# Rank loop of a graph network's sort: one product for two lookups, one sum for a group of four columns

## The diff under test

For each pair of columns one `tensor_tensor` multiplies both lookups with both one-hot rows, once both key sums have been issued. The sum over the 128 entries is no longer made by the product's own accumulator: one `tensor_reduce` for each group adds up the products of its four columns, after a wait on the group's last `s_first`, and `vstep` makes DVE wait for it to end.

```diff
-                    if k == 0:
+                    if k == 1:
                         dve.wait_ge(s_look, u + 1)
-                    nc.vector.scalar_tensor_tensor(
-                        scr2[:, u % 2, k, :], LOOK[u % 2][:, k, 0:P], 1.0, B16[:, b, j, :], ALU.mult, ALU.mult,
-                        accum_out=first[:, s, j:j + 1])
-                    if k == 1:
+                        nc.vector.tensor_tensor(scr2[:, u % 2, :, :], LOOK[u % 2][:, :, 0:P],
+                                                B16[:, b, j - 1:j + 1, :], ALU.mult)
                         nc.vector.tensor_copy(more[:, q % 2, s * EG + j - 1:s * EG + j + 1, :],
                                               LOOK[u % 2][:, :, P:P + 3]).then_inc(s_first, 1)
+                dve.wait_ge(s_first, (g + 1) * (EG // 2))
+                vstep(nc.vector.tensor_reduce(first[:, s, :], scr2.rearrange("p n k e -> p (n k) e"), AX.X, ALU.add))
                 if g + 1 == ENDS[q]:
                     rows_vector(dve, q)
```

## The program it belongs to

```python
E, M = 3125, 50000                     # nodes; the edge list has 53125 entries
edge_index = jnp.stack([src, dst])
h = relu(layernorm(x))
x = x + L0(h, edge_index, edge_attr_8, ...)   # attention, 8 heads, softmax over the edges of a dst node
h = relu(layernorm(x))
x = x + L1(h, edge_index, ...)                # two layers, 4 heads, sums over the edges of a src node
...
out = jax.ops.segment_sum(msg, dst_e, num_segments=E)
```

## The kernel as it stood

| | before |
|---|---|
| time, median of 3 | 2736.86 us (2736.55 to 2738.3) |
| the profiled execution | 2734.6 us, span 2732.8 us |
| busy: PE, DVE, ACT, POOL | 1987.7, 1757.9, 1134.5, 1714.7 us |
| scatters (L663, POOL) | 416, 998 ns each, first at 86.55 us; usual distance of two starts 1.26 us |
| lookup product and sum (L520, DVE), 100 to 1000 us | 400 shown, 287 ns each, each with an accumulator read of 82 ns |
| product of 128x256 f32, one operand in PSUM (L975, DVE) | 417 ns each |
| last lookup product of the loop (L520) | 573.16 us |
| DVE's wait for the load of the sorted table (before L930) | 43.9 us, ends at 656.86 us |
| PE clock granted, 100 to 540 us | 0.50 of full speed |

### Its profile

The page is one execution under the profiler, slowest core; times in us unless marked ns, Lnnn a source line. Parts: engine busy times, 40 slices in busy tenths (PEclk is TensorE's granted clock), DMA queues, the critical chain, the costliest instruction groups (busy, mean ns, idle before and its releaser), DMA issues.

```text
span 2732.8 us, 37984 instructions
## 1 busy us (share of the span) xinstructions
PE 1987.7 (73%) x10636; PEld 1636.8 (60%) x10636; DVE 1757.9 (64%) x6156; ACT 1134.5 (42%) x3028; POOL 1714.7 (63%) x1755
## 2 busy tenths in 40 slices
PE   7788888851376657760996777898776777778885
PEld 5555555541344434430884777898774777777774
DVE  9777778781489887759984445445446454454445
ACT  8444444430055556540123444444443444443441
POOL 1477777776777777760001777777771777777770
PEclk9555555555578888775997777656776777776765
DMA  2000000012222222230002444444452444444442
GB/s 87 3 5 5 5 5 5 5 29 76 80 74 79 74 79 80 80 55 0 2 2 88 130 129 128 131 131 127 131 122 78 130 127 130 131 126 129 127 115 28
DMA packets 114113, 209.46 MB, mean 77 GB/s; under 512 B 46138, under 2 KB 57212, under 8 KB 113532
## 3 DMA queue, kind: packets, MB, share of 16 engines
q0 software_dynamic: 69632, 146.42, 19.6%
q1 hardware_dynamic: 44284, 60.61, 7.2%
HBM read 193.30 MB, written 13.60 MB: 76 GB/s over the span
## 4 chain that ended last, share of the span: by engine, by line
POOL 44%; PE 19%; issue 16%; DVE 15%; DMA 3%; ACT 3%; DVEq 0%; POOLq 0%; SPq 0%
POOL arena L1315 18%; POOL kv L1315 12%; POOL kv L921 12%; PE PS L605 5%; PE PS L1182 5%; DVE arena L444 2%; PE PS L582 2%; POOL sorted_d L663 2%; DVE arena L520 2%; DVE arena L514 1%; ACT arena L617 1%; PE PS L602 1%; DVE arena L439 1%; DMA kv<-kv_d,S 1%; PE PS L562 1%
## 5 line engine op out<-in xcount | busy, mean ns | idle before, releaser
L1315 POOL DMA_INDIRECT arena<-kv_d,S x528 | 513.5, 973 | 160.8 <-issue 159.9
L1315 POOL DMA_INDIRECT kv<-kv_d,S x352 | 343.2, 975 | 363.1 <-DMA kv_d<-arena 256.5
L1418 PE MATMUL PS<-work,R 128*128 128x128 f32 x1760 | 524.3, 394 | 25.8 <-DVE work L1350 25.2
L663 POOL DMA_INDIRECT sorted_d<-S,rows x416 | 415.2, 998 | 198.7 <-issue 119.9
L1409 PE MATMUL PS<-arena,work 128*128 x1760 | 369.2, 375 | 218.1 <-DVE work L1334 205.6
L921 POOL DMA_INDIRECT kv<-kv_d,S x440 | 427.6, 972 | 146.6 <-issue 124.3
L1409 PEld LDWEIGHTS PS<-arena,work 128*128 128x128 f32 x1760 | 318.5, 271 | 230.5 <-issue 230.0
L1418 PEld LDWEIGHTS PS<-work,R 128*128 128x128 f32 x1760 | 375.0, 263 | 42.2 <-issue 41.3
L1420 PEld LDWEIGHTS PS<-wts,R 128*128 128x128 f32 x1760 | 369.1, 259 | 0.0
L759 PE MATMUL PS<-kv,work 128*128 128x440 f16 x832 | 223.2, 426 | 142.8 <-DVE work L737 141.3
L1391 ACT ACTIVATE wts<-red 128x16 f32<-128x16 f32 x220 | 47.5, 216 | 638.2 <-DVE red L1342 638.2
(11 more groups left out here) (266 smaller groups left out, 3158.8 us busy)
## 6 DMA issues: line engine op xcount, KB each, us to landing
work<-segT_d SPq DMA_DIRECT2D x165, 256.0 KB, 3.4
kv<-kv_d,S POOLq DMA_INDIRECT x792, 2.5
arena<-kv_d,S POOLq DMA_INDIRECT x528, 2.8
sorted_d<-S,rows POOLq DMA_INDIRECT x416
kv_d<-arena SPq DMA_DIRECT2D x12, 512.0 KB, 2.9
sorted_d<-S SPq DMA_DIRECT2D x1, 2200.0 KB, 7.9
S<-sorted_d SPq DMA_DIRECT2D x1, 2040.0 KB, 8.6
work<-in_edge_attr_dram SPq DMA_DIRECT2D x1, 1660.0 KB
```

The lines of the kernel that those rows point to most:

```text
L663: gp.indirect_dma_start(out=sorted_d, out_offset=bass.IndirectOffsetOnAxis(ap=rows0[0:n, c:c + 1], axis=0), in_=S0[0:n, c, :], in_offset=N ...
L1315: gp.indirect_dma_start(out=ring[s][:, j, :], out_offset=None, in_=kv1_d[l], in_offset=bass.IndirectOffsetOnAxis(ap=S1[:, t, 1:2], axis=0) ...
L1418: nc.tensor.matmul(PS[:, ds(blocks[g % 3][j] * DM, DM)], R[:, s, j, :], vw[:, n % 3, j, :], start=False, stop=True, skip_group_check=True)
```

## Timing with the edit

The edit hardly moved the run time (+0.19%).

The kernel after takes 2742.65 us (median of 32 runs, 2736.82 to 2748.25) against 2736.99 us (32 runs) for the kernel before in the same sessions: ratio 1.0019, 95% interval 1.0014 to 1.0025, so 4 to 7 us slower.

The account below looks back on a forecast made before the run. POOL's scatters were taken to set the stage's end, so the longer DVE-PE loop costs only at the start: 2.6 us over 13 groups and perhaps half a microsecond of lookup waits; 2736.9 + 3 = 2740 us, range 2736 to 2745 us.

Parts of the forecast that it names:

- POOL's scatters set the end of the sort: In the sort stage: POOL busy from 144.40 to 645.88 us; the DVE-PE loop done at 573 us, 72 us ahead.
- the stretch from a lookup to the next one-hots: On DVE in the loop: from 1.09 us to some 1.3 us, about 0.2 us more a group.
- only the 13 groups before POOL falls behind count: At the loop's start, ahead of the rows POOL awaits at 144.40 us: 13 x 0.2 = 2.6 us added.
- The further half microsecond, for waits for lookups: At the start, before POOL falls behind: perhaps half a microsecond more of waits for lookups.
- the new products, with an input in PSUM, don't stretch scatters: DVE products beside POOL's scatters: a scatter that met a product with an operand in PSUM took 0.95 us.
- POOL's own pace of 20.2 us for sixteen columns: POOL's scatters after 144.40 us: 1.26 us from start to start, some 20.2 us for sixteen columns.
- the way to 2770 us: Strongest way to clearly slower: new products stretch some 70 scatters by 0.44 us each; slower by over 0.2% given 0.13.

## Afterwards

### Why the prediction was right, and what it lacked

The forecast was 2740 us, 3 us more than before, with nothing else changing the end; measured were 2742.65 us, +3.8 to +6.8 us by the interval. It was right in its direction, in its range (2736 to 2745 us) and in most of the mechanism, but about half of the loss came from a term that it put at nothing. The range was wide enough for that term; nothing in the sum stood for it. The chance of 0.83 went to a change within 0.2%, and the ratio of 1.0019 with its interval up to 1.0025 lies on that border.

- That POOL's scatters set the end of the sort, and the DVE-PE loop does not: right. With the change from group 13 on alone the loop ended 19.8 us later and the time was 2738.37 us against 2739.13. DVE's wait for the sorted table fell from 43.9 to 27.0 us and took the delay up.
- That the stretch from a lookup to the next one-hots grows from 1.09 us to some 1.3: it measured 1.24 us. Four groups with their row numbers went from 18.7 to 19.6 us, 0.23 a group where 0.2 was said. Part of it is an operation of the row numbers (a `tensor_scalar`, 128x16) that took 0.17 or 0.18 us in every such batch before and 0.38 or 0.39 in 13 of 23 after, each time until the scatter beside it was over.
- That only the 13 groups before POOL falls behind count, 13 x 0.2 = 2.6 us: right. The start of the 37th scatter, the one at which POOL last waits long for row numbers, moved 2.45 us, counted from the prefix sum ahead of the loop, and with the change in those groups alone 2.48 us. The further half microsecond, for waits for lookups, doesn't show in it.
- That the new products, with an input in PSUM, don't stretch scatters: right; none of the 19 scatters that started in one was longer than 0.97 us.
- The step that failed is the silent one, that POOL's own pace of 20.2 us for sixteen columns would stay what it was. The one-hot product that was already there, 128x512 with both inputs in SBUF, holds up a scatter that starts while it runs, by up to 0.5 us. A scatter alone takes 0.96 us. The longer loop shifted products and scatters against each other: nearly as many scatters began inside that product (44, before 49), but all 44 early enough to be held up, for 13.7 us in all, where before only 27 were, for 9.6 us. Other operations, most of them behind the loop, stretched the scatters by 1.6 us less than before, so from the 37th scatter to the last it is 2.4 us more (16.7 instead of 14.3). The prediction had the mechanism in hand, as the way to 2770 us, but looked only at whether the new products were of that kind.

So the measured outcome has two main causes of like size. The reduction of 512 elements (0.72 us) in the chain from lookup to one-hots outweighs the key sum and the second product that left it, worth 2.45 us over the first 13 groups. And scatters are stretched by 2.4 us more, net, because one-hot products with two SBUF inputs meet them at a worse moment; 2.0 us of it reach the last scatter. Together 4.45 us of the 4 to 7. That these two are the causes is shown from both sides: with the reduction issued behind the next group's one-hots, the same DVE work took 2733.48 us against 2739.13, 2 to 7 us less than the kernel before, since both terms shrank (the start came 1.2 us earlier than before, the stretches were 10.7 us instead of 14.3); with the one-hot products reading one input from PSUM the scatters were stretched by 3.8 us and not 16.7, and the kernel after took 2732.09 us against 2739.43 for the kernel before. What is left, about 1 us, is within the spread of single runs and stays open: behind the last scatter the profiled executions of these kernels took 2086 to 2096 us, with no code changed there. The second term by itself is seen in the traces and not in the times: with the change from group 13 on alone, its 2.2 us lie at the edge of an interval of -2.5 to +2.2 us.

This agrees with the Trainium skill, "SBUF — State Buffer", section "Who interferes with whom": a DVE instruction with two SBUF inputs contends with a GpSimd instruction that reads SBUF, and one with at most one SBUF input, outside the modes that use both ports, does not; a `tensor_reduce` never does on trn2. By that rule the new product and the reduction are harmless and the one-hot product is not, as the traces show with 0.96 against up to 1.47 us. The scatters beside the casts behind the loop, which read one SBUF input and cost 0.15 to 0.19 us, fit it only if those casts ran in such a mode; no trace here shows that.

### What to carry to other kernels

When an engine issues transfers back to back and is the bound, its pace is not a constant: look which instructions of the other engine its longer ones begin in, and whether a changed loop period will bring more of them together; a faster loop can fall into step with it and lose (with only the order of the sums changed, 4.5 us were won at the start and 8.3 lost behind it). Fewer, larger DVE instructions didn't help here, where the merged one moved into the chain between two engines; issued behind the next one-hots, off that chain, it cost nothing. A loop that feeds a slower engine counts only until that engine falls behind; count the iterations to there.

### What the runs showed of the hardware

The scatter waits for what is left of the product. With 0.54 us left at its start it took 1.36 us, with 0.40 left 1.24 us, 0.40 and 0.28 us above 0.96. So it went in all kernels with the product's inputs both in SBUF: what was left, less 0.11 to 0.14 us, and nothing to speak of when 0.14 us or less were left. A scatter already under way when the product began was not stretched: 57 cases before and 53 after, none above 0.98 us. Nor was one that began in a reduction, 44 with the reduction moved off the stretch and 48 in the kernel after with one SBUF input.

Of the small one-hot product (128x128, two SBUF inputs, 0.29 us) the two kernels say nothing: the 26 and 23 scatters that began in it alone did so in its last 0.14 us or in its first 0.02. With only the order changed, one began 0.13 us into it, 0.07 us ahead of the 128x512 product, and took 1.58 us, as if held through both:

```profile
393.70 0.27 DVE L439 TENSOR_TENSOR arena<-iota,arena 128x128 f16<-128x128 f16 x1
393.83 1.58 POOL L663 DMA_INDIRECT sorted_d<-S,rows  x1 [0.31 <-issue]
393.90 0.67 DVE L444 TENSOR_TENSOR arena<-iota,arena 128x512 f16<-128x512 f16 x1
```

A single SBUF input is no guarantee. Behind the loop, in the kernel before, a scatter beside a cast lost 0.15 us (0.29 us of the cast were left):

```profile
589.74 0.38 DVE L677 CAST arena<-arena 128x416 f16<-128x416 int32 x1
589.83 1.11 POOL L663 DMA_INDIRECT sorted_d<-S,rows  x1 [0.30 <-issue]
```

The wait goes the other way too. In the kernel after a `tensor_scalar` that took 0.17 or 0.18 us before was held to the end of the scatter that was under way (322.87 + 0.39 = 323.26, 322.32 + 0.96 = 323.28):

```profile
322.32 0.96 POOL L663 DMA_INDIRECT sorted_d<-S,rows  x1 [0.30 <-issue]
...
322.87 0.39 DVE L538 TENSOR_SCALAR arena<-arena 128x16 f32<-128x16 f32 x1
```

Reading the 128x512 product's first input from PSUM, in f32 and not f16, left its duration at 0.68 us.

The length of a stretch can close the gap between two periods: three scatters at 1.26 us and one stretch of 0.28 us were the 4.07 us of a loop whose only bound was PE, and so most one-hot products of that loop were met.
